# Indirect DMAs of GpSimd for the turned first weights of the experts and the last output rows

### What does this kernel compute?

```python
# x: [8, 256, 128], 16 heads of 8, 8 experts with 512 hidden units
mod = (silu(c) @ wmod).reshape(8, 6, 1, 128)          # sa, ca, ga, sb, cb, gb
h = layernorm(x) * (1 + ca) + sa
x = x + ga * attention(h, Wq, bq, Wk, bk, Wv, bv, Wo, bo, rel_bias)
h = layernorm(x) * (1 + cb) + sb
# gate: weight-normed logits, softmax, top 2 of 8 experts -> mask per expert
for i in range(8):
    W1, W2 = wn(w1_v[i], w1_g[i]), wn(w2_v[i], w2_g[i])  # w1_v[i]: [512, 128]
    y += mask_i * (silu((h * mask_i) @ W1.T + b1[i]) @ W2.T + b2[i])
x = x + gb * y
```

### What does the change do?

The load of w1_t leaves SyncE. GpSimd makes a column of 128 row numbers by iota, gathers the 128 rows of 2 KB of an expert's w1_t with an indirect DMA, and adds 128 to the numbers for the next expert, at head 8 of a batch; the next gather is issued at head 15, once VectorE has read the old contents (L759). ScalarE waits for the two turned weights apart. The output rows of the last group, two plain stores of 128 KB by SyncE before, are four indirect stores of 64 KB by GpSimd, each of 128 rows by row numbers made at the start; the first two follow the first half's sum, the others the second's. The plain loads of w2_t and the stores of the first three groups stay on SyncE.

```diff
--- before.py
+++ after.py
@@ -162,6 +162,8 @@
         top_no = sb("top_no", [P, GT, 2])
         chosen = sb("chosen", [P, 3, GT, E])
         mask_t = sb("mask_t", [E, GROUP])
+        w1_rows = sb("w1_rows", [P, 1], U32)
+        out_rows = sb("out_rows", [P, GT], U32)
 
         mask_rows = nc.dram_tensor("mask_rows", [E, GROUP], F32, kind="Internal").ap()
         mask_wide = probs[:, :, :, :].rearrange("p e k s -> p e (k s)")
@@ -238,6 +240,10 @@
         s_nrm = sem("norm_done")
         s_ns = sem("norm_scale_step")
         s_exp_t = sem("expert_weights_turned_loaded")
+        s_w1_at = sem("w1_rows_step")
+        s_w1_in = sem("w1_turned_loaded")
+        s_out_at = sem("out_rows_ready")
+        s_out_last = sem("last_rows_stored")
         s_w1h = sem("w1_hi_done")
         s_w2h = sem("w2_hi_done")
         s_w1l = sem("w1_lo_done")
@@ -282,7 +288,8 @@
         x_dram = x.rearrange("b (t p) d -> p (b t) d", p=P)
         w1_dram = w1_v.rearrange("e (k p) d -> p (e k) d", p=P)
         w2_dram = w2_v.rearrange("e d h -> d e h")
-        w1_t_dram = w1_in_hid.rearrange("e d h -> d e h")
+        w1_t_rows = w1_in_hid.rearrange("e d h -> (e d) h")
+        out_flat = out.rearrange("b s d -> (b s) d")
         w2_t_dram = w2_hid_out.rearrange("e (k p) d -> p (e k) d", p=P)
         out_dram = out.rearrange("b (t p) d -> p (b t) d", p=P)
 
@@ -355,7 +362,6 @@
                 sp.dma_start(w2_raw[:, :], w2_dram[:, bass.ds(e, 1), :]).then_inc(s_exp_w, 16)
 
             def load_expert_t(e):
-                sp.dma_start(w1_t[:, :].unsqueeze(1), w1_t_dram[:, bass.ds(e, 1), :]).then_inc(s_exp_t, 16)
                 sp.dma_start(w2_t[:, :, :], w2_t_dram[:, bass.ds(e * HC, HC), :]).then_inc(s_exp_t, 16)
 
             load_band(0)
@@ -370,7 +376,6 @@
 
                 sp.wait_ge(s_sq, (HC + 1) * e)
                 load_expert(e)
-                sp.wait_ge(s_w1l, e)
                 sp.wait_ge(s_w2l, e)
                 load_expert_t(e)
 
@@ -400,11 +405,8 @@
                 sp.wait_ge(s_final, g)
                 sp.dma_start(out_dram[:, bass.ds((g - 1) * GT, GT), :],
                              x_sb[:, bass.ds((g - 1) * GT, GT), :]).then_inc(s_out, 16)
-            for i in range(2):
-                sp.wait_ge(s_final, GROUPS + i)
-                at = slice((GROUPS - 1) * GT + i * QT, (GROUPS - 1) * GT + (i + 1) * QT)
-                sp.dma_start(out_dram[:, at, :], x_sb[:, at, :]).then_inc(s_out, 16)
-            sp.wait_ge(s_out, 16 * (GROUPS + 1))
+            sp.wait_ge(s_out, 16 * (GROUPS - 1))
+            sp.wait_ge(s_out_last, 16 * GT)
 
 
         @block.gpsimd
@@ -415,7 +417,18 @@
             pool.wait_ge(s_ident0, 1)
             pool.affine_select(out=ident[:, :], in_=ident[:, :], compare_op=ALU.not_equal, fill=1.0, base=0,
                                pattern=[[-1, P]], channel_multiplier=1).then_inc(s_ident, 1)
+            pool.iota(w1_rows[:, :], pattern=[[0, 1]], base=0, channel_multiplier=1).then_inc(s_w1_at, 1)
+            pool.iota(out_rows[:, :], pattern=[[P, GT]], base=(GROUPS - 1) * GROUP,
+                      channel_multiplier=1).then_inc(s_out_at, 1)
             pool.wait_ge(s_consts, 2)
+
+            def load_w1(e):
+
+                at = counted(pool, e + 1)
+                pool.wait_ge(s_consts, 2)
+                pool.wait_ge(s_w1_at, at)
+                pool.indirect_dma_start(w1_t[:, :], None, w1_t_rows, bass.IndirectOffsetOnAxis(
+                    ap=w1_rows[:, 0:1], axis=0)).then_inc(s_w1_in, 16)
 
             def row_rstd(b):
 
@@ -435,6 +448,7 @@
                         pool.tensor_copy(sel[:, i, to, :, r, :], ones[:, from_, :, :]).then_inc(s_sel, 1)
                 if i == 0:
                     row_rstd(0)
+            load_w1(0)
             pool.memset(v_wide[:, :, :, :], 0.0).then_inc(s_vz, 1)
             pool.wait_ge(s_vz, 1)
             for u in range(2):
@@ -471,6 +485,16 @@
                     at_least(pool, s_ns, 3 * b)
                     pool.tensor_tensor(norm[:, 0:HC + 1], norm_sq[:, 0:HC + 1], half[:, 0:HC + 1],
                                        ALU.pow).then_inc(s_nrm, 1)
+                if nxt and h == 8:
+                    loaded = counted(pool, 16 * (b + 1))
+                    pool.wait_ge(s_consts, 2)
+                    pool.wait_ge(s_w1_in, loaded)
+                    pool.tensor_scalar(w1_rows[:, :], w1_rows[:, :], P, None, ALU.add).then_inc(s_w1_at, 1)
+                if nxt and h == 15:
+                    used = counted(pool, b + 1)
+                    pool.wait_ge(s_consts, 2)
+                    pool.wait_ge(s_w1l, used)
+                    load_w1(b + 1)
                 if not nxt and h == 4:
 
                     front(0)
@@ -498,6 +522,11 @@
                     pool.tensor_tensor(summed, summed, masked[:, e % 2, :], ALU.add).then_inc(s_sum, 1)
 
             groups(pool, expert_step)
+            pool.wait_ge(s_out_at, 1)
+            for t in range(GT):
+                pool.wait_ge(s_final, GROUPS + t // QT)
+                pool.indirect_dma_start(out_flat, bass.IndirectOffsetOnAxis(ap=out_rows[:, t:t + 1], axis=0),
+                                        x_sb[:, (GROUPS - 1) * GT + t, :], None).then_inc(s_out_last, 16)
 
 
         @block.vector
@@ -931,9 +960,10 @@
                                    accum_out=norm_sq[:, HC:HC + 1]).then_inc(s_sq, 1)
                 if own and h == 7:
 
-                    act.wait_ge(s_exp_t, 32 * (b + 1))
+                    act.wait_ge(s_w1_in, 16 * (b + 1))
                     act.activation(w1_hi[:, bass.ds(b, 1), :], w1_t[:, :].unsqueeze(1), ACT.Copy).then_inc(s_w1h, 1)
                 if own and h == 12:
+                    act.wait_ge(s_exp_t, 16 * (b + 1))
                     act.activation(w2_hi[:, bass.ds(b, 1), :, :], w2_t[:, :, :].unsqueeze(1),
                                    ACT.Copy).then_inc(s_w2h, 1)
                 if prev and h == 9:
```

### What does the profiler show before the change?

How to read it: one execution, slowest core, us unless ns; L and a number is a source line. 1 busy time by engine, 2 the same in 40 slices (tenths; PEclk the granted TensorE clock), 3 DMA queues, 4 the chain that set the end, 5 groups by cost and what they waited for, 6 DMA issues and landing times.

```text
span 398.5 us, 9031 instructions
## 1 busy us (share of the span) xinstructions
PE 363.5 (91%) x2401; PEld 278.5 (70%) x2401; DVE 329.2 (83%) x1117; ACT 301.0 (76%) x557; POOL 196.9 (49%) x330
## 2 busy tenths in 40 slices
PE   8698889798888979899899999999999999999993
PEld 7465666576666657566668787887878878788881
DVE  4758979787897979789957889898898898888884
ACT  2356776767768676876688888997888888898883
POOL 5567888878888887878600222122122122121213
PEclk9759999999999999999999999999999999999997
DMA  8910111121111111110032000330013200320000
GB/s 241 354 57 2 54 54 53 53 53 53 26 39 41 53 53 53 53 52 3 2 127 89 0 0 3 107 108 26 0 23 114 103 0 0 109 105 28 0 0 27
DMA packets 18919, 23.07 MB, mean 58 GB/s; under 512 B 1192, under 2 KB 15536, under 8 KB 17872
## 3 DMA queue, kind: packets, MB, share of 16 engines
q1 hardware_dynamic: 18896, 22.80, 17.5%
HBM read 21.68 MB, written 1.11 MB: 57 GB/s over the span
## 4 chain that ended last, share of the span: by engine, by line
PE 50%; DVE 4%; ACT 3%; issue 2%; POOL 0%; DVEq 0%; ACTq 0%; POOLq 0%
PE bank L1229 21%; PE bank L1217 20%; PE bank L1015 5%; PE bank L1137 2%; DVE squares L609 1%; ACT probs L917 1%; PE bank L1107 1%; DVE h_lo L805 1%; PE bank L1085 1%; DVE z L682 1%; DVE h_hi_rest L800 1%; DVE band L830 0%; ACT z L978 0%; ACT L962 0%; ACT squares L926 0%
## 5 line engine op out<-in xcount | busy, mean ns | idle before, releaser
L460 POOL TENSOR_SCALAR w<-z,z_max 128x256 f32<-128x256 f32 x256 | 133.7, 535 | 41.2 <-issue 29.7
L682 DVE CUSTOM_DVE_ANT_0 z<-bank,band 128x256 f32<-128x256 f32 x256 | 95.7, 418 | 26.9 <-issue 20.4
L978 ACT ACTIVATE z<-bank,cols,w_scale 128x512 f32<-128x512 f32 x128 | 99.5, 778 | 23.3 <-PE bank L1217 22.8
L917 ACT ACTIVATE probs<-bank 128x512 f32<-128x512 f32 x128 | 72.8, 595 | 39.3 <-PE bank L1015 38.2
L498 POOL TENSOR_TENSOR band<-band 128x512 f32<-128x512 f32 x24 | 32.8, 1365 | 108.5 <-DVE band L830 108.5
L1015 PE MATMUL bank<-ident,w 128*128 128x128 f32 x512 | 73.7, 287 | 0.6 <-ACT probs L917 0.6
L1015 PEld LDWEIGHTS bank<-ident,w 128*128 128x128 f32 x512 | 56.8, 144 | 19.7 <-issue 14.3
L805 DVE TENSOR_TENSOR h_lo<-z,qk_parts 128x512 fp32r<-128x512 f32 x64 | 43.7, 691 | 19.2 <-ACT qk_parts L985 18.2
L805 DVE TENSOR_TENSOR h_lo<-z,h_hi_rest 128x512 fp32r<-128x512 f32 x64 | 55.9, 907 | 2.1 <-ACT h_hi_rest L985 1.3
L1137 PE MATMUL bank<-probs,v_wide 128*32 128x256 f32 x512 | 35.1, 392 | 18.3 <-ACT probs L917 9.5
L1217 PE MATMUL bank<-stack,w_hi 128*128 128x512 f32 (+1 forms) x128 | 51.7, 404 | 0.1
(11 more groups left out here) (136 smaller groups left out, 606.3 us busy)
## 6 DMA issues: line engine op xcount, KB each, us to landing
probs<-mask_rows SPq DMA_DIRECT2D x8, 1024.0 KB, 4.6
w_raw<-in_w_v_dram SPq DMA_DIRECT2D x16, 256.0 KB, 2.9
band<-in_rel_ext_dram SPq DMA_DIRECT2D x4, 768.0 KB, 8.4
w_t<-in_w_in_hid_dram SPq DMA_DIRECT2D x8, 256.0 KB, 2.7
w_t<-in_w_hid_out_dram SPq DMA_DIRECT2D x8, 256.0 KB, 3.1
x_sb<-in_x_dram SPq DMA_DIRECT2D x1, 896.0 KB, 6.9
out_dram<-x_sb SPq DMA_DIRECT2D x3, 256.0 KB, 2.3
wmod_sb<-in_wmod_dram SPq DMA_DIRECT2D x1, 384.0 KB, 3.5
```

What stands on the lines that cost most here:

```text
L460: sub = pool.tensor_scalar(w[:, h % WR, qt, :], z[:, h % ZR, qt, :], -1.0, z_max[:, h % ZR, qt:qt + 1], ALU.mult, ALU.add)
L682: last = dve.tensor_tensor_reduce(z[:, h % ZR, qt, :], score_bank[h % SB][:, qt * S:(qt + 1) * S], band[:, h, last_key:last_key + S][:, :: ...
L917: act.activation(probs[:, slot, :, :], turned_bank[h % 2][:, :].rearrange("p (k q) -> p k q", k=QT), ACT.Exp, scale=-1.0).then_inc(s_p, 1)
L978: act.activation(hidden[:, t % HR, :], bank[t % 2][:, :], ACT.Silu, bias=cols[:, C_B1 + t:C_B1 + t + 1], scale=w_scale[:, e, t % HC:t % HC ...
```

### How fast was the old version?

| what | value |
|---|---|
| times of three runs | 402.64, 400.46, 402.73 us |
| the profiled execution's own time | 400.28 us |
| its span | 398.5 us |
| TensorE (PE) busy | 363.5 us, 91% of the span |
| VectorE (DVE) busy | 329.2 us, 83% |
| ScalarE (ACT) busy | 301.0 us, 76% |
| GpSimd (POOL) busy | 196.9 us, 49% |
| granted TensorE clock, mean | 0.977 |

### What did the forecast say?

TensorE was taken as the limit in the eight attention batches, and the tail as wholly on the path. 402.64 + 3.3 for the tail + 1.0 for the batches gave about 407; predicted 407.0 us, range 403.2 to 411.0.

### What happened to the run time?

Slower: a run takes 1.8% more time than it did.

The changed kernel takes 409.76 us (median; 407.92 to 410.89), the kernel before 402.69 us beside it: the ratio is 1.018, with a 95% interval of 1.013 to 1.024. That is 7.1 us more.

A forecast was written before the change was run, and what follows sets the result against it.

The forecast's parts named there:

- the two terms that were named: Kernel's tail: four indirect stores add 3 to 3.5 us; attention batches: added GpSimd work costs about 1 us in all.
- the upper end: Attention batches: 411.0 us, for a GpSimd held up at each batch boundary by 1 us.
- The step: Tail, wholly on the path: GpSimd builds four indirect stores one after the other from 395.6, about 4 us, landing 2 us later.
- The step that failed: Attention batches: eight buffers between GpSimd and TensorE mostly absorb a 1 to 1.5 us delay at head 15; 0.1 to 0.2 us a batch.
- The way to no change: Issues cost GpSimd about 0.4 us, last expert loads come earlier; tail adds under 0.5 us, about 402.5; within 1% had 0.41.
- The way to worse: Attention batches: GpSimd held up at each batch boundary by 1 us, giving 411 us; no chance of its own.

### Why the time came out in the range, with two of its terms too small

The forecast was 407.0 us in 403.2 to 411.0, slower; measured were 409.76 against 402.69 us. The direction and the range held. The forecast growth of 4.3 us was short of the measured 7.1, and the growth is made of the two terms that were named, both too small. That the time still lay in the range is in part luck: the upper end stood for a hold-up that did not come in that form.

**The main cause: four indirect stores, issued one behind the other by GpSimd at the end of the kernel, cost 4.86 us.** The forecast was 3 to 3.5 us. From the start of the first of the last two sums to the end of the span it is 3.38 us before and 8.24 us after; with the stores alone put back to SyncE it is 3.42 us and the kernel takes 405.62 us, with two of the four left it is 6.36 us, and with two plain stores issued by GpSimd in their place 4.9 us. The step was right in its mechanism (everything behind the first sum is on the path, and GpSimd issues in a row) and wrong in two sizes:

- The issues were taken as about 1 us apart, four in 4 us. They are 0.96 to 1.08 us long with 0.30 us between, and take 4.88 us from the first start to the last end.
- The first was taken to start at once behind the first sum. It starts 0.86 us behind it, where SyncE took 0.03 us.
- The 2 us from the last issue to the end were right: 2.07 us.

Of the Trainium skill, DMA: Bandwidth & Descriptors, section "Anatomy of one DMA — SWDGE (gpsimd) path", gives a DMA on GpSimd's path a fixed cost of about 2.0 us. The landing here agrees with it: 2.3 us from issue to landing in the median of the four. It is the queueing of the issues in front of it that decided.

**The second cause: 0.40 us in each of six batches, 2.4 us, and not through the path that was looked at.** The forecast was 0.1 to 0.2 us a batch (of 22.94 us, not about 24), on the ground that eight buffers lie between GpSimd and TensorE. Its prices were right (gather about 1 us, measured 1.10; increment under 0.5, measured 0.24; no wait for the gathered rows shows, which land in 3.6 us). The step that failed is that only the flow from GpSimd to TensorE was asked for slack. The loss came through VectorE. GpSimd, made late by the gather, runs four subtractions without a gap; VectorE's addition on two columns for the next batch's statistics comes amid them and takes 1.14 us instead of 0.17. VectorE's idle time of 0.44 us behind it takes up part of that; the rest makes VectorE late with the copy of the values that TensorE waits for, and TensorE waits 0.62 us a batch there instead of 0.22. With the loads alone put back to SyncE the period is 22.94 us again and the kernel takes 407.19 us. With the gather two heads earlier, where GpSimd had idle time, the addition takes 0.17 us and the period is 23.01 us; what is left of the loss falls in one batch, where another VectorE instruction is held up, 1.65 us instead of 0.94.

Which of VectorE's instructions is held up, and for how long, moves with shifts of 0.2 us and not with the work added. A power of nearly the gather's length in its place left the addition at 0.17 us and lost 0.11 us a batch; with a small operation of 0.23 us behind the power it was 0.31; with one behind the gather the addition took 0.53 us, and only 0.09 was lost. The losses of these three are the growth of the next two VectorE instructions on the same path, which make the normed rows: 0.92, 1.12 and 0.91 us instead of 0.81. The 0.53 us of the last one fitted into VectorE's idle time. So the loss of a batch is accounted for from VectorE's timeline in all four kernels, to 0.03 us.

Why an instruction is held up as long as it is, is shown only in part. The held addition ended 0.04 us behind the start of one of GpSimd's subtractions in the changed kernel, and the addition with the power and the small operation 0.03 us behind one; with the gather and the small operation it ended 0.14 us behind one (89.83 against 89.69 us). The Trainium skill, SBUF — State Buffer, section "SBUF: two separate sides", tells of an exclusive lock on the port pair that VectorE and GpSimd share, held for a whole instruction; of VectorE's instructions it names those in a mode with two ports and those with two inputs in SBUF. Ends near such boundaries agree with that, and the low part of the weights, held up once with the gather two heads earlier, has two inputs in SBUF; in which mode the addition runs no row here shows. In the changed kernel two boundaries (90.11 and 90.57 us) passed before the instruction went on, and why is open. Also open is whether the gather's own writing of descriptors takes part.

The two terms, 4.86 + 6 x 0.40 = 7.3 us, make up the 7.1 us of the medians. Undone one at a time they give back 4.1 and 2.6 us of the medians.

**The start is not shown to be a cause.** The two profiled executions differ by 10.0 us, and 2.9 us of that lie before GpSimd's first subtraction of a row maximum (14.44 us before, 17.34 after); with the six batches and the end, 2.9 + 2.4 + 4.9 us, they are accounted for to 0.2 us. The forecast was that the loads at the start cost nothing. What speaks for it: kernels that load all weights by SyncE have the power of the first looped batch at 41.26 to 44.87 us, kernels with the gather at 41.09 to 45.01, and the medians leave about 0.5 us beside the two terms (405.62 us with the stores put back, which is 2.9 us above the kernel before, of which 2.4 are the batches). What stays open: three of six kernels with the gather made their first subtraction at 17.34 or 17.35 us, and none of the four without it later than 15.61.

**The way to no change** asked for issues of about 0.4 us on GpSimd and a gain from SyncE's freed waits. Issues came 1.27 us apart, plain ones of GpSimd still 0.78 us, and no gain from SyncE's freed waits showed.

**The way to worse** had GpSimd held up by 1 us at each batch boundary, 411 us in all. It was VectorE that was held up, by 0.97 us, and 0.40 of it reached TensorE.

### What carries over to other kernels?

Keep the stores behind the last result on an engine that issues them at once, and as few as the data allow: every issue in the row is on the path in full, and here one indirect store per 64 KB cost 1.27 us. When work is added to an engine that has idle time, do not only ask who waits for its results; look at what its neighbour does when it runs without gaps, and where that neighbour has idle time to take the delay up. Put the added work where idle time stands: moving the gather by two heads gave back 0.33 of 0.40 us a batch. When a period grows, compare the waits of the limiting engine one by one: here three were equal and the fourth was the whole difference.

### What did the runs show of the hardware that was not expected?

- A VectorE instruction on 2 columns, 0.17 us before the change, took 1.14 us in the midst of GpSimd's back-to-back subtractions of 0.47 us.
- An indirect store comes up only 0.86 to 0.94 us behind the end of the sum that releases it, even with nothing ahead of it on GpSimd; a plain one of GpSimd 0.66 us, one of SyncE 0.03 us.
- The first microseconds differ between executions: sixteen turnings of a square that take 1.91 us before, and as much in three kernels with the gather, took 3.60 us in the changed kernel, both at a printed granted clock of 1.00. In both, some 12 us at or near 0.50 (1.2 GHz) follow. Three of the ten traces, all of kernels with the gather, show the longer turnings; the cause is open.
